# First attention: scores over three banks each, one maximum per head, weighting in halves

## What was changed

- From block 7 on the first scores rotate over banks 0, 1 and 2, and until block 24 the second scores over banks 3, 4 and 5.
- From block 7 on VectorE takes one maximum per head (128x512) in place of one per pair of heads (128x1024). The first seven blocks keep one per pair.
- In a step, second scores of one head and first scores of the other row half alternate. The weighting of a block is cut into two halves of 256 columns, one behind the third and one behind the fourth pair of scores.
- The last projection job (key chunk 3, bank 6) is cut in two: one half at the end of step 6, the other in step 7 in the place of the weighting, which has nothing to weigh there. Its two output steps on ScalarE and VectorE move from step 6 and 7 to places within step 7.

```diff
+    OTHER_SIDE = (1, 0, 3, 2)
...
+    def first_bank(n, j):
+        return OTHER_SIDE[j] if n < BEHIND else ((n - BEHIND) * G + j + 2) % 3
+
     def again_bank(n, h):
-        return 2 * (alone_pair(n, h) % 3) + h % 2 if n >= ALONE else 4 + h % 2
+        return 2 * (alone_pair(n, h) % 3) + h % 2 if n >= ALONE else 3 + (n * G + h + 2) % 3
+
+    def maxima_of(n, j):
+
+        return 2 * n + j // 2 + 1 if n < BEHIND else 2 * BEHIND + (n - BEHIND) * G + j + 1
+
+    def first_free(n, j):
+
+        if n < BEHIND:
+            return maxima_of(n - 1, j) if n else None
+        if n == BEHIND and j < 3:
+            return maxima_of(n - 1, 2 * (first_bank(n, j) // 2))
+        return maxima_of(n, j) - 3
...
-    HEADS_IN = {3: 4, 4: 5, 5: 6, 6: 7}
+    HEADS_IN = {3: 4, 4: 5, 5: 6}
+    LAST_HEADS = len(HEADS) - 1
...
+            if n == BEHIND - 1:
+                project_heads(LAST_HEADS, 0)
...
             if n:
-                pe.wait_ge(maxed, 2 * (n - 1) + h // 2 + 1)
+                pe.wait_ge(maxed, first_free(n, j))
...
-            elif n * G + h >= 2:
-                pe.wait_ge(exped, n * G + h - 1)
+            elif n * G + h >= 3:
+                pe.wait_ge(exped, n * G + h - 2)
+            elif h == 1:
+                pe.wait_ge(maxed, maxima_of(BEHIND - 1, 2))
...
-        def context(n):
+        def context(n, half):
...
+            of = slice(half * S // 2, (half + 1) * S // 2)
             for h in range(G):
-                mm = pe.matmul(bank[6][h * VW:(h + 1) * VW, :], vst[t % VBUFS][:, q, h, :], pT[n % 2][:, h, :],
-                               start=(q == 0), stop=(q == NB - 1))
-            mm.then_inc(weighted, 1)
+                mm = pe.matmul(bank[6][h * VW:(h + 1) * VW, of], vst[t % VBUFS][:, q, h, :], pT[n % 2][:, h, of],
+                               start=(q == 0 and half == 0), stop=(q == NB - 1), skip_group_check=True)
+            if half == 1:
+                mm.then_inc(weighted, 1)
...
-            if again is not None:
-                second_scores(again, 0)
-                second_scores(again, 1)
-            if weigh is not None and n < BLOCKS:
-                context(weigh)
-            for h in (2, 3):
+            for h in range(G):
                 if again is not None:
                     second_scores(again, h)
                 if n < BLOCKS:
-                    first_scores(n, 3 - h)
-            if n < BLOCKS:
-                first_scores(n, 2)
-                first_scores(n, 3)
+                    first_scores(n, h)
+                if h < 2:
+                    continue
+                if weigh is not None and n < BLOCKS:
+                    context(weigh, h - 2)
+                elif again == 0 and h == 2:
+                    project_heads(LAST_HEADS, 1)
...
-            dve.tensor_reduce(negmax[t % 2][:, q, 2 * pair:2 * pair + 2], psum[:, 2 * pair:2 * pair + 2, :], AX_X,
-                              ALU.max, negate=True).then_inc(maxed, 1)
+            if n < BEHIND:
...
+                return
+            for j in (2 * pair, 2 * pair + 1):
+                h = OTHER_SIDE[j]
+                dve.wait_ge(scored, n * G + j + 1)
+                dve.tensor_reduce(negmax[t % 2][:, q, h:h + 1], bank[first_bank(n, j)], AX_X, ALU.max, negate=True
+                                  ).then_inc(maxed, 1)
...
                 maximum(n, 1)
+                if n == BEHIND:
+                    out(LAST_HEADS)
```

More of the change, by code:

```diff
@@ L602, in beside, with first_scores @@
                     project_heads(HEADS_IN[n], half)
-        def first_scores(n, h):
+            if n == BEHIND - 1:
+                project_heads(LAST_HEADS, 0)
+        def first_scores(n, j):
             t, q = divmod(n, NB)
+            h = OTHER_SIDE[j]
             if q == 0:
@@ L608, in first_scores @@
             if n:
-                pe.wait_ge(maxed, 2 * (n - 1) + h // 2 + 1)
+                pe.wait_ge(maxed, first_free(n, j))
             stack, rows = stack_of(t, h), head_rows(h, 0, SLOTS)
-            pe.matmul(bank[h], stack[rows, Q_SIDE, q * P:(q + 1) * P], stack[rows, K_SIDE, :],
+            pe.matmul(bank[first_bank(n, j)], stack[rows, Q_SIDE, q * P:(q + 1) * P], stack[rows, K_SIDE, :],
                       start=True, stop=True).then_inc(scored, 1)
@@ L623, in second_scores @@
                 if pair < 2:
-                    pe.wait_ge(maxed, 2 * (BLOCKS - 1) + pair + 1)
-                else:
+                    pe.wait_ge(maxed, maxima_of(BLOCKS - 1, 2 + pair))
+                if pair:
                     pe.wait_ge(exped, ALONE * G + 2 * (pair - 2))
-            elif n * G + h >= 2:
-                pe.wait_ge(exped, n * G + h - 1)
+            elif n * G + h >= 3:
+                pe.wait_ge(exped, n * G + h - 2)
+            elif h == 1:
+                pe.wait_ge(maxed, maxima_of(BEHIND - 1, 2))
             stack, rows = stack_of(t, h), head_rows(h, 0, SLOTS + 2)
@@ L631, in second_scores @@
                       start=True, stop=True).then_inc(rescored, 1)
-        def context(n):
+        def context(n, half):
             t, q = divmod(n, NB)
[L635 to L641, removed]
+            if half == 0:
+                pe.wait_ge(exped, (n + 1) * G)
+                if n == 0:
+                    pe.wait_ge(out_lo, 8)
+                if q == 0:
+                    pe.wait_ge(v_ok, t + 1)
+                    if t:
+                        pe.wait_ge(cT_ok, t)
+            of = slice(half * S // 2, (half + 1) * S // 2)
             for h in range(G):
-                mm = pe.matmul(bank[6][h * VW:(h + 1) * VW, :], vst[t % VBUFS][:, q, h, :], pT[n % 2][:, h, :],
-                               start=(q == 0), stop=(q == NB - 1))
-            mm.then_inc(weighted, 1)
+                mm = pe.matmul(bank[6][h * VW:(h + 1) * VW, of], vst[t % VBUFS][:, q, h, :], pT[n % 2][:, h, of],
+                               start=(q == 0 and half == 0), stop=(q == NB - 1), skip_group_check=True)
+            if half == 1:
+                mm.then_inc(weighted, 1)
         def turn_maxima(t):
@@ L745, in tensor @@
             if weigh is not None and n >= BLOCKS:
-                context(weigh)
+                context(weigh, 0)
+                context(weigh, 1)
             if n == BLOCKS + BEHIND - 1:
@@ L854, in maximum @@
             t, q = divmod(n, NB)
-            dve.wait_ge(scored, n * G + 2 * pair + 2)
             if q == 0 and pair == 0 and t >= 2:
                 dve.wait_ge(msplit_ok, t - 1)
-            dve.tensor_reduce(negmax[t % 2][:, q, 2 * pair:2 * pair + 2], psum[:, 2 * pair:2 * pair + 2, :], AX_X,
-                              ALU.max, negate=True).then_inc(maxed, 1)
+            if n < BEHIND:
+                dve.wait_ge(scored, n * G + 2 * pair + 2)
+                dve.tensor_reduce(negmax[t % 2][:, q, 2 * pair:2 * pair + 2], psum[:, 2 * pair:2 * pair + 2, :], AX_X,
+                                  ALU.max, negate=True).then_inc(maxed, 1)
+                return
+            for j in (2 * pair, 2 * pair + 1):
+                h = OTHER_SIDE[j]
+                dve.wait_ge(scored, n * G + j + 1)
+                dve.tensor_reduce(negmax[t % 2][:, q, h:h + 1], bank[first_bank(n, j)], AX_X, ALU.max, negate=True
+                                  ).then_inc(maxed, 1)
         def split_maxima(t):
-            dve.wait_ge(maxed, (t + 1) * NB * 2)
+            dve.wait_ge(maxed, maxima_of((t + 1) * NB - 1, G - 1))
             if t:
@@ L1019, in scalar @@
                     exponents(again, slice(h, h + at_once))
+                    if again == 0 and h == 2:
+                        out(LAST_HEADS)
                     if m_turn == T - 1 and h == 0:
```

## What the kernel has to compute

```python
def _L0_attn_ref(x, attn_qkvw, attn_qkvb, attn_ow, attn_ob):
    HEADS = 32
    B, S, H = x.shape                                  # 2, 512, 512
    hd = H // HEADS
    scale = 1.0 / np.sqrt(hd)
    qkv = x @ attn_qkvw + attn_qkvb
    ...
    scores = jnp.einsum('bhqd,bhkd->bhqk', q, k) * scale
    probs = jax.nn.softmax(scores, axis=-1)
    ctx = jnp.einsum('bhqk,bhkd->bhqd', probs, v)
    ...
    return ctx @ attn_ow + attn_ob

x = x + _layernorm(_L0_attn_ref(_layernorm(x, axis=-1), ...), axis=-1)
```

## Baseline

| | before |
|---|---|
| time, median of 3 runs | 418.74 us (414.14 to 419.32) |
| the profiled execution's own time | 419.67 us |
| span of the slowest core (core 3) | 417.9 us |
| spans of all cores | 410.1 to 417.9 us |
| granted TensorE clock, mean by core | 0.940 to 0.968 |
| TensorE busy, share of the span | 373.9 us, 89% |
| VectorE | 262.7 us, 63% |
| ScalarE | 212.1 us, 51% |
| all maxima (L858), 64 of them | 75.7 us, 1218 ns each |

### One profiled run, no edit

How to read it: one execution, slowest core, us unless ns; L and a number is a source line. 1 busy time by engine, 2 the same in 40 slices (tenths; PEclk the granted TensorE clock), 3 DMA queues, 4 the chain that set the end, 5 groups by cost and what they waited for, 6 DMA issues and landing times.

```text
span 417.9 us, 5397 instructions; the slowest of 8 cores (410.1 to 417.9 us)
## 1 busy us (share of the span) xinstructions
PE 373.9 (89%) x1881; PEld 258.5 (62%) x1881; DVE 262.7 (63%) x477; ACT 212.1 (51%) x368; POOL 184.5 (44%) x259
## 2 busy tenths in 40 slices
PE   4999989999999899999999999997899999996562
PEld 3777643334333324677777889775788888885351
DVE  3968996488889841655848444556765686656322
ACT  1731244477777775233433232765766687665010
POOL 3583369523493510105344201080867866675400
PEclk9899985599999989999999999999999999998958
DMA  7966240433340310902000205432054235520000
GB/s 193 333 164 104 44 73 2 73 54 59 55 71 2 102 29 3 296 5 100 2 0 0 103 0 202 141 102 100 0 202 175 104 125 201 203 100 2 0 0 25
DMA packets 13754, 37.08 MB, mean 89 GB/s; under 512 B 3052, under 2 KB 3196, under 8 KB 11424
## 3 DMA queue, kind: packets, MB, share of 16 engines
q1 hardware_dynamic: 13440, 36.35, 29.5%
q10 hardware_dynamic: 288, 0.39, 0.5%
HBM read 30.05 MB, written 0.26 MB: 73 GB/s over the span
## 4 chain that ended last, share of the span: by engine, by line
PE 56%; DVE 14%; ACT 10%; DMA 7%; issue 6%; POOL 5%; SPq 1%; POOLq 0%; DVEq 0%; ACTq 0%
PE psum L289 19%; PE psum L630 9%; PE psum L643 9%; PE psum L1205 6%; DMA ctx<-in_wo 5%; PE psum L1191 3%; POOL spare L1588 3%; PE psum L611 3%; ACT spare L1789 2%; ACT psum L1795 2%; DVE ln_stats L1310 2%; DVE m_down L1864 2%; DMA v<-in_x 1%; ACT qk L1761 1%; PE psum L661 1%
## 5 line engine op out<-in xcount | busy, mean ns | idle before, releaser
L858 DVE TENSOR_REDUCE small<-psum 128x2 f32<-128x1024 f32 x64 | 75.7, 1218 | 19.9 <-PE psum L611 19.3
L1129 POOL TENSOR_TENSOR ln_rstd<-ln_eps,neghalf 128x1 f32<-128x1 f32 x16 | 8.8, 551 | 86.5 <-DVE ln_eps L1318 86.5
L1588 POOL TENSOR_TENSOR spare<-ctx,spare 128x2048 fp32r<-128x2048 f32 x7 | 32.3, 4614 | 24.5 <-ACT spare L1789 24.5
L973 ACT ACTIVATE x_res<-psum 128x512 f32<-128x512 f32 (+1 forms) x56 | 34.2, 662 | 16.2 <-PE psum L630 15.3
L1588 POOL TENSOR_TENSOR qk<-ternary,qk 128x2048 fp32r<-128x2048 f32 x8 | 36.8, 4600 | 11.8 <-ACT qk L1761 11.8
L973 ACT ACTIVATE wkv_raw<-psum 128x512 f32<-128x512 f32 (+1 forms) x58 | 33.9, 636 | 10.8 <-PE psum L630 10.5
L289 PE MATMUL psum<-spare,m_down 128*128 128x512 f32 x132 | 34.0, 408 | 2.7 <-DVE m_down L1864 2.7
L1864 DVE TENSOR_TENSOR m_up<-psum,m_gate 128x512 fp32r<-128x512 f32 (+1 forms) x32 | 18.5, 620 | 28.5 <-ACT m_gate L1801 21.0
L289 PEld LDWEIGHTS psum<-spare,m_down 128*128 128x128 f32 x132 | 24.8, 193 | 10.5 <-DVE m_down L1864 4.6
L1864 DVE TENSOR_TENSOR m_down<-psum,m_down 128x512 fp32r<-128x512 f32 (+1 forms) x24 | 16.4, 690 | 18.2 <-ACT m_down L1779 13.1
L1205 PE MATMUL psum<-m_down,qk 128*128 128x512 f32 x96 | 24.3, 402 | 0.0
(11 more groups left out here) (245 smaller groups left out, 966.3 us busy)
## 6 DMA issues: line engine op xcount, KB each, us to landing
ternary<-in_wq SPq DMA_DIRECT2D x7, 1024.0 KB, 8.2
ctx<-in_wo SPq DMA_DIRECT2D x7, 1024.0 KB, 6.2
m_up<-qk SPq DMA_DIRECT2D x30, 64.0 KB, 2.3
spare<-qk SPq DMA_DIRECT2D x24, 64.0 KB, 2.4
v<-in_x SPq DMA_DIRECT2D x2, 512.0 KB, 6.1
ctx<-in_qkvw SPq DMA_DIRECT2D x1, 1024.0 KB, 9.9
wkv_raw<-in_qkvw SPq DMA_DIRECT2D x1, 1024.0 KB, 12.3
x_res<-in_qkvw SPq DMA_DIRECT2D x1, 1024.0 KB, 14.6
```

The costliest lines, as they stand in the source:

```text
L858: dve.tensor_reduce(negmax[t % 2][:, q, 2 * pair:2 * pair + 2], psum[:, 2 * pair:2 * pair + 2, :], AX_X, ALU.max, negate=True).then_inc(ma ...
L973: act.activation(pT[n % 2][:, heads, :], psum[:, at:at + width, :], ACT.Exp).then_inc(exped, width)
L1588: pool.tensor_tensor(flat(lo), flat(raw), flat(hi).bitcast(F32), ALU.subtract).then_inc(sem.sem, 1)
```

## A guess before measuring

At full clock VectorE's maxima and its wait for first scores were taken to set the pace, at half clock TensorE. Gains of 2 + 3 + 2 = 7 us gave 412 us, range 404 to 420.

## On the chip

The kernel now needs 0.65% more time.

The changed kernel takes 420.66 us (median of 20 runs, 417.32 to 423.07); the kernel before, run beside it, 418.71 us. The ratio is 1.0065, with a 95% interval of 1.0038 to 1.0091: slower by 0.65%, where 412 us had been forecast. Ratios and mean clocks here leave out runs in which one die was disturbed; the times beside them are medians of all runs.

A forecast was written before the change was run, and what follows sets the result against it.

The forecast's parts named there:

- The half projection: Block 7, where TensorE waits for ScalarE's exponents: half a projection, 1.5 us, goes into that wait.
- less half clock: Filling block 7's wait may make the clock fall less or return earlier; full escape 7 us, chance one in three.
- Three banks: From block 7 on, interleaved scores with three banks each take away VectorE's 0.74 us wait per block for first scores.
- The maxima: From block 7 on, four maxima of 512 columns for two of 1024 cost VectorE about 0.3 us more a block.
- The strongest way to a slower time: A single maximum costs 0.75 us, VectorE needs 3.4 us a block, TensorE waits: 7 us more, 426 us; slower 0.07.
- Half clock blocks: Five TensorE-bound blocks at clock 0.50, 4.55 us each: scores paired on two row halves save about 0.6 us each.
- 2 us from the full clock: Blocks at full clock: VectorE at about 2.95 us leaves 0.1 us gain a block, some 2 us over 20 blocks.
- 3 us from the half clock: Five blocks at half clock, each about 0.6 us shorter by scores in pairs: 3 us.
- 2 us from a returning clock: Clock falling less or returning earlier after block 7: full escape 7 us at one chance in three, about 2 us.

## Review

### Why the prediction was wrong

The main cause of the slower time is the last projection job, half of which the change moves from step 6 into step 7. With the job alone put back, the kernel took 417.36 us, ratio 0.9951 to the kernel before, where the whole change has 1.0065. So the move costs about 1.1% (1.0065 / 0.9951), and the rest of the change gains 0.5%, where 7 us, 1.7%, had been forecast.

**The half projection was to fill a wait of block 7. This is the step that failed.** The prediction saw TensorE wait there for ScalarE's exponents, put 1.5 us of matmuls into that wait, and gave a chance to less half clock by it. The wait was 0.84 us, and the prediction did not ask what the job had covered where it stood. VectorE is late in steps 2 to 7, with ternary marks (comparisons of weights with limits) between its maxima. In the kernel before, the whole job ran until 57.4 us while VectorE finished. After the change TensorE reaches step 7 early and stands idle until block 6's last maximum, 1.95 us on the slowest core; the clock falls; the other half runs at half clock (2.9 us in place of 1.5) between first scores; and the next maxima, late by this, keep TensorE for another 1.92 us in step 8. With the job back these two waits were 0.57 and 0.30 us on the slowest core. Over all eight cores the waits for maxima in steps 7 and 8 came to 4.5 us on average after the change and to 1.8 us with the job back. The fall of the clock is less even: on two cores it came before the half projection, on four within it, and on two 3.7 us or more after it. That VectorE's lateness is the other half of the cause is supported, not shown: with the ternary marks cut to a few columns, the change with its moved job had a ratio of 0.9966 and the first wait fell to 0.89 us, while the kernel before gained nothing from the same cut (1.0013); but these two intervals overlap, and the wait of step 8 stayed.

**Three banks make the first scores depend on VectorE sooner.** The prediction counted three banks for each kind of scores as slack. Before, each head had its own bank and waited for its pair's maximum of the block before; with three, a first score waits for the maximum three heads back. Between the maxima of blocks 7 and 8 VectorE has a projection's output, the split of the maxima and two ternary marks, 3.7 us from 64.1 to 67.8 us; those lie behind the wait of step 8. GpSimd's fills beside them made it longer: with the fills moved away it was 1.6 us on every core, against 2.55 us on average. The rotation also begins in bank 2, by which the first of block 7's first scores waits for block 6's last maximum in place of its first; what that costs was not measured.

**The clock.** One chance in three was given to less half clock. The profile showed more: five cores in place of three at 0.50 from 75 to 80 us. Even with the job put back, timed runs had a mean granted clock of 0.950 over all cores, and the kernel before beside them 0.962. At the end of the loop it went the other way: from 140 to 150 us six cores of the kernel before fell to half clock for part of the time, and none after the change. Filling the idle time of step 7 with spare matmuls held the clock until the half projection was through; the total of 418.07 us (0.9966 to 1.0061) doesn't separate it from the change. From 55 to 105 us TensorE was at half clock for 13.2 us on average over the eight cores before, 22.2 us after and 18.4 us with the job put back, in one profiled execution each; so a part of the longer half clock belongs to the rest of the change. That the job's move costs the 1.1% is shown; how this divides into waits, clock and stretched VectorE work stays open. So is open whether its place on TensorE alone does it, since its outputs on ScalarE and VectorE were put back with it.

**The maxima were sized too high.** Four single maxima were estimated at 0.3 us a block more; they took 2.48 against 2.36 us, 0.12 more. A block at full clock gained 0.19 us (3.13 to 2.94 us over 50 us), not 0.1; the forecast's own 3.10 less 2.95 us is 0.15, or 3 us over 20 blocks and not 2. The strongest way to a slower time, a single maximum of 0.75 us, did not come: it took 0.68 us alone and 0.62 us in a row. The Trainium skill, page "VectorE: DVE Perf Modes", section on the TRN2 errata, gives 120 cycles plus one for each element of a PSUM source at 0.96 GHz, by which two more maxima would cost 0.25 us a block, as an estimate; the row of four shows half of that.

**Half clock blocks** were to gain 0.6 us, for which the forecast showed no row, and gained 0.23 (4.55 to 4.32 us).

**The sum.** 2 us from the full clock, 3 us from the half clock and 2 us from a returning clock made 7 us. What the change has without its moved job is 0.5%, some 2 us of 418.7: the blocks' gains are there, and the waits that the new order has left in its entry and the longer stretch at half clock probably take much of them; no run parts these.

### What to carry to other kernels

Work that is moved into one wait may have been covering another: before it is moved, read what the other engines finish while it runs, and where the next wait on them stands. Fewer rotating buffers make an in-order engine meet its partner's lateness sooner; here the maxima were quick enough, but the work between them was not. A change-over to another rotation has a wait of its own: begun at block 11, clear of the projections, it cost TensorE 2.35 us on seven cores, and the kernel gained no more (ratio 0.9947) than with the projection job put back (0.9951). A change of several parts is best timed with its smallest part undone: here that part decided the sign.

### What the runs showed of the hardware

GpSimd's fills held VectorE's copies and marks over SBUF. A copy of 16 columns took 1.40 us beside four fills of 0.5 us each, and 0.27 us with the fills moved; with the marks cut, a mark of 8 columns took 2.10 us against 0.29 us. After the change one such operation was held on six cores, and it ended within 0.3 us of the last fill on each. Maxima, which read PSUM, were not held: 1.21 to 1.23 us each beside the same fills in the kernel before. The Trainium skill, page "SBUF — State Buffer", section "Who interferes with whom", says that GpSimd and a VectorE operation that uses both ports block each other for a whole instruction, by who issued first. The traces agree as to blocking; there VectorE waited not for one fill but until the last of the row had ended.

After the change TensorE had the same idle time in step 7 on all eight cores, 1.94 to 1.96 us. On six of them the clock fell within 2 us of its end, on the other two 6 and 9 us after it. Once the clock had fallen, TensorE without a gap in its busy time did not bring it back soon: cores 1 and 3 after the change show 5.00 us busy of 5.00 at 0.50, from 75 to 80 us.
